# The output projection of a windowed attention, from fp32 to three f32r products

## The diff under test

OT and WoT each get a high part (rounded to f32r by a ScalarE copy) and a low part (the difference, by VectorE for OT in every tile and by GpSimd for the weight once). The projection becomes, for each of four slices of 128 channels, high x high, high x low and low x high.

```diff
-        OT = s.sb("OT", [P, HP * P])
+        OThi, OTlo = s.sb("OThi", [P, HP * P], F32R), s.sb("OTlo", [P, HP * P], F32R)
+        Wohi, Wolo = s.sb("Wohi", [P, HP, C], F32R), s.sb("Wolo", [P, HP, C], F32R)
...
             # GpSimd, once, behind the low part of the QKV weights
+            pool.wait_ge(wohi_made, 1)
+            pool.tensor_tensor(flat(Wolo[:]), flat(WoT[:]), flat(Wohi[:]).bitcast(F32), ALU.subtract).then_inc(wolo_made, 1)
...
             act.activation(flat(Whi[:]), flat(Wst[:]), ACT.Copy).then_inc(split, 1)
+            act.wait_ge(w_loaded, 16)
+            act.activation(flat(Wohi[:]), flat(WoT[:]), ACT.Copy).then_inc(wohi_made, 1)
             act.wait_ge(turned, 1)
             act.activation(S[:], ps[2][:, 0:SEG], ACT.Copy).then_inc(split, 1)
...
                         act.wait_ge(pv_done, b * TB + u + 1)
-                        act.activation(OT[:], bank_v[:], ACT.Copy).then_inc(oT_made, 1)
+                        act.activation(OThi[:], bank_v[:], ACT.Copy).then_inc(oT_made, 1)
...
                 for t in range(TB + 3):
                     v = t - 3
+                    if v >= 0:
+                        dve.wait_ge(oT_made, b * TB + v + 1)
+                        dve.tensor_tensor(OTlo[:], bank_v[:], OThi[:].bitcast(F32), ALU.subtract).then_inc(oTlo_made, 1)
...
             pe.wait_ge(wlo_made, 1)
-            pe.wait_ge(w_loaded, 16)
+            pe.wait_ge(wolo_made, 1)
...
                         i = b * TB + v
-                        pe.wait_ge(oT_made, i + 1)
+                        pe.wait_ge(oTlo_made, i + 1)
...
                         for p in range(HP):
-                            ins = pe.matmul(bank_o[:, 0:C], OT[:, P * p:P * (p + 1)], WoT[:, p], start=(p == 0), stop=(p == HP - 1))
+                            for n, (o, w) in enumerate(((OThi, Wohi), (OThi, Wolo), (OTlo, Wohi))):
+                                ins = pe.matmul(bank_o[:, 0:C], o[:, P * p:P * (p + 1)], w[:, p],
+                                                start=(p == 0 and n == 0), stop=(p == HP - 1 and n == 2))
                         ins.then_inc(projected, 1)
```

More of the change, by code:

```diff
@@ L614, in windowed_attention @@
         pv_done, oT_made = s.sem("w_pv"), s.sem("w_oT")
+        oTlo_made, wohi_made, wolo_made = s.sem("w_oTlo"), s.sem("wohi_made"), s.sem("wolo_made")
         projected, z_made, out_made = s.sem("w_projected"), s.sem("z_made"), s.sem("out_made")
```

## The program it belongs to

```python
def local_attn(x, Wqkv, Wout):          # x: layer-normalised, (4, 1024, 256)
    q, k, v = jnp.split(x @ Wqkv.T, 3, axis=-1)      # 8 heads of 64
    ...                                  # windows of 64 tokens, each sees itself and its two neighbours
    attn = jax.nn.softmax(sim, axis=-1)
    o = jnp.einsum('bhnij,bhnjd->bhnid', attn, ve)
    o = o.transpose(0, 2, 3, 1, 4).reshape(b, n, H * DH)   # 512 channels
    return o @ Wout.T                    # 512 -> 256
```

## Where the time went without the edit

| | us |
|---|---|
| runs: median (lowest to highest) | 979.1 (975.36 to 988.06) |
| profiled execution, its time | 973.83 |
| its span | 972.0 |
| PE busy | 862.3 (89%) |
| PEld busy | 731.1 (75%) |
| DVE busy | 513.7 (53%) |
| ACT busy | 541.0 (56%) |
| POOL busy | 257.3 (26%) |
| mean granted TensorE clock | 0.957 of full |

### Profiler output for the unedited kernel

How to read it: one execution, slowest core, us unless ns; L and a number is a source line. 1 busy time by engine, 2 the same in 40 slices (tenths; PEclk the granted TensorE clock), 3 DMA queues, 4 the chain that set the end, 5 groups by cost and what they waited for, 6 DMA issues and landing times. The chain is left out here.

```text
span 972.0 us, 20438 instructions
## 1 busy us (share of the span) xinstructions
PE 862.3 (89%) x7222; PEld 731.1 (75%) x7222; DVE 513.7 (53%) x1454; ACT 541.0 (56%) x2125; POOL 257.3 (26%) x208
## 2 busy tenths in 40 slices
PE   4889989998999993898999989998998999698985
PEld 3689978997998982676887778776887678566644
DVE  2557757767766666434453344535766645434422
ACT  2678767857876872456554564554553466343312
POOL 3023313313322333013230224202440146431000
PEclk9999999999999997799999989999999999899976
DMA  9500100000000012000010001100010032100000
GB/s 267 175 26 25 41 16 22 33 33 11 32 33 12 33 34 71 1 1 12 24 45 12 1 12 34 45 1 1 29 39 23 1 115 66 61 23 6 5 6 5
DMA packets 31684, 34.89 MB, mean 36 GB/s; under 512 B 4145, under 2 KB 29809, under 8 KB 31601
## 3 DMA queue, kind: packets, MB, share of 16 engines
q1 hardware_dynamic: 29920, 30.80, 9.8%
q0 software_dynamic: 960, 2.62, 0.9%
q10 hardware_dynamic: 720, 0.39, 0.2%
HBM read 16.50 MB, written 13.11 MB: 30 GB/s over the span
## 5 line engine op out<-in xcount | busy, mean ns | idle before, releaser
L276 ACT ACTIVATE cross_probs<-psum,cross_mx 128x77 f32<-128x77 f32 x512 | 159.1, 360 | 57.4 <-DVE cross_mx L355 57.2
L711 POOL TENSOR_TENSOR window_E<-window_E,window_wrc 128x768 f32<-128x768 f32 x64 | 92.6, 1466 | 274.5 <-DVE window_wrc L1076 267.6
L779 ACT ACTIVATE window_E<-psum,window_wmx 128x192 f32<-128x192 f32 x256 | 104.8, 435 | 80.5 <-DVE window_wmx L1026 80.5
L202 POOL TENSOR_TENSOR cross_probs<-cross_probs,cross_rc 128x1232 f32<-128x1232 f32 x32 | 72.3, 2261 | 231.1 <-DVE cross_rc L396 231.1
L276 ACT ACTIVATION_READ_ACCUMULATOR cross_probs<-psum,cross_mx 128x1 f32 x512 | 124.0, 242 | 0.0
L510 PE MATMUL psum<-cross_Uhi,cross_pThi 128*128 128x256 f32 x320 | 93.2, 291 | 7.8 <-DVE cross_pTlo L363 7.8
L510 PE MATMUL psum<-cross_Uhi,cross_pTlo 128*128 128x256 f32 x320 | 90.5, 283 | 0.0
L510 PE MATMUL psum<-cross_Ulo,cross_pThi 128*128 128x256 f32 x320 | 90.5, 283 | 0.0
L1168 PE MATMUL psum<-window_ysplit,window_Whi 128*128 128x512 f32 x256 | 78.9, 414 | 5.0 <-DVE window_ysplit L852 2.6
L510 PEld LDWEIGHTS psum<-cross_Uhi,cross_pThi 128*128 128x128 f32 x320 | 60.9, 190 | 9.5 <-issue 6.7
L1026 DVE TENSOR_REDUCE window_wmx<-psum 128x4 f32<-128x768 f32 x64 | 59.6, 955 | 15.7 <-PE psum L1204 14.0
(11 more groups left out here) (248 smaller groups left out, 2025.2 us busy)
## 6 DMA issues: line engine op xcount, KB each, us to landing
all_XR<-x SPq DMA_DIRECT2D x4, 1024.0 KB, 12.8
x_rows<-cross_x1b SPq DMA_DIRECT2D x32, 128.0 KB, 1.7
all_XR<-cross_x1b SPq DMA_DIRECT2D x32, 128.0 KB, 2.0
z_rows<-all_XR SPq DMA_DIRECT2D x32, 128.0 KB, 1.7
out<-window_outb SPq DMA_DIRECT2D x32, 128.0 KB, 1.7
window_Wst<-WqkvT SPq DMA_DIRECT2D x1, 1536.0 KB, 6.4
cross_WqT<-xWqT SPq DMA_DIRECT2D x1, 1024.0 KB, 17.7
cross_Wo<-xWo SPq DMA_DIRECT2D x1, 1024.0 KB, 12.2
```

What stands on the lines that cost most here:

```text
L202: pool.tensor_tensor(pr, pr, cols(rc[:, t % 2], M), ALU.mult).then_inc(probs_made, 1)
L276: ins = act.activation(probs[:, t % 4, at], banks_s[j][:, M * hd - c0:M * (hd + 1) - c0], ACT.Exp, bias=mx[:, t % 2, hd:hd + 1], accum_out ...
L711: pool.tensor_tensor(e, e, cols(rc[:, t % 2, 4 * g:4 * g + 4], 3 * W), ALU.mult).then_inc(probs_made, 1)
L779: ins = act.activation(E[:, t % 3, h], head_bank(h), ACT.Exp, bias=mx[:, t % 2, h:h + 1], accum_out=sm[:, t % 2, h:h + 1])
```

## On the chip

Run time went up by 1.9%.

| | before | after |
|---|---|---|
| median of the runs, us | 978.22 (975.06 to 988.06, 6 runs) | 998.23 (991.43 to 1005.97, 6 runs) |
| ratio, 95% interval | | 1.0192 (1.0141 to 1.0244) |
| profiled execution, its time | 973.83 | 1005.97 |
| its span | 972.0 | 1004.2 |
| PE busy | 862.3 | 876.4 |

The change makes the kernel about 1.9% slower, some 19 us. The execution that was profiled is the longest of its six and has the lowest granted clock of them (0.933; the others 0.935 to 0.949), so its trace shows 32 us where the runs' medians differ by 20.

A forecast was written before the change was run, and what follows sets the result against it. TensorE was taken to bound the windowed stage. The terms, -9.3 + 6.0 + 0.6 + 1.6 + 1.0, summed to -0.1 us, nothing; beside a median of 979.1 us the likeliest time was put at 977 us, range 968 to 987.

The forecast's parts named there:

- The products' gain: Projection in the windowed stage: twelve f32r products take 1.44 us against 1.73 us in fp32, saving 9.3 us over 32 tiles.
- In the middle of a batch row ... the wait is hidden: Mid-row tiles: TensorE scores the next tile and transposes during VectorE's subtraction, so its wait was expected to cost nothing.
- The row ends: Last projection of a row: starts 2.0 us later in each of three rows, 6.0 us, and about 0.6 us in the last.
- The two projections ahead of the last: In each row, the two projections before the last lose perhaps 0.2 us each, 1.6 us in all.
- The subtraction at 0.589 us: VectorE's subtraction of 128x512 from PSUM, for the attention output's low half, was priced at 0.589 us.
- The stage's start: Ahead of the windowed stage: GpSimd gets 2.2 us of extra work, of which 1 us was put on the path.
- The way to the slower side: Every tile: VectorE's extra 0.59 us delays maxima, then exponentials; with row ends about 998 us; slower by over 2%: chance 0.05.

## Afterwards

### Why the forecast of no change was wrong

The main cause: a VectorE subtraction of 0.69 us, which makes the low half of the attention output in every tile, delays what stands behind it in VectorE's order, and at the row ends it comes late itself. With it and its wait taken out, and TensorE's twelve f32r products kept, the kernel took 0.9996 times the time of the kernel before (0.9944 to 1.0049); with it and fp32 products it took 1.0304 times (1.0223 to 1.0384); the change itself took 1.0192 times. The forecast was 977 us with 987 us as its upper end; the runs gave 998.2 us.

The granted clock of TensorE divides the loss roughly. At nearly the same clock the change took 991.4 us (at 0.949) where the kernel before took 979.0 us (0.948), and 999.2 us (0.939) where that took 987.1 us (0.940). So some 12 of the 19 us are there at equal clock. The rest goes with a lower clock, 0.941 in the mean of the change's six runs and 0.945 in twenty runs of the kernel before. This is an estimate, as the clocks of the six runs in the table's column of before are not known and single runs are compared.

- **The products' gain, 0.29 us a tile, 9.3 us in 32 tiles.** In a steady tile of the first two rows, where TensorE is the limit, the size came out: 8.50 to 8.20 us. But the twelve products took 1.53 us, not 1.44, as the first stands 0.20 to 0.22 us ahead of the second, and the fp32 time of 1.73 us came from a tile near the row's end; there the gain was 0.20 us, and the 0.3 us of the steady tiles come from fp32 products that took 1.81 us. It was wrong to count the gain in all 32 tiles. In the third row no part of it arrives even without the subtraction (8.17 us a tile before, 8.17 after), since the next transposes wait for ScalarE; in the fourth row 7.59 went to 7.41 us without the subtraction and to 7.55 with it.
- **"In the middle of a batch row ... the wait is hidden".** This is the step that failed. The forecast asked whether TensorE waits for the subtraction. But for one projection of the first two rows it hardly does in the middle of a row; yet what stands behind the subtraction in VectorE's order comes later. In the first two rows that costs nothing, as VectorE would be waiting there for TensorE's sum. In the third, the routing's bisection follows, then the maxima, the exponentials and TensorE's transposes, a chain without slack: 8.17 us a tile became 9.60, and the row 8.8 us longer (49.8 to 58.6), of which 1.9 us are the row end and 6.9 us the middle that was put at nothing. The subtraction's 0.69 us grew to 1.43 us a tile because it pushed a 128x4 step of the bisection, which has both of its inputs in SBUF, into a second multiply of GpSimd, whose end it then waited for. With the subtraction moved behind the bisection's candidate and compare steps the tile took 8.77 us.
- **The row ends, 2.0 us each.** Right in size: the last two projections of the first three rows went from 5.12 to 6.99 us apart. Left out was what the gap does to TensorE's clock. Behind the first row's gap of 2.33 us the granted clock was 0.50, that is 1.2 GHz, from 516 to 524 us, where it was 1.00 before. Adding (1 - granted clock) x 2 us over windows of 2 us, from 406 us to the stage's end, gives 6.8 us before, 23.9 us in the change and 8.5 us without the subtraction, in one execution each: 17 us of clock, of which only the part in which TensorE limits counts as time. The change's trace is an unlucky one here: with the same row ends and the subtraction moved in the third row alone, the sum was 13.7 us. With the last tile of each row freed of the subtraction the sum was 8.5 us, the ratio 1.0117 (1.0046 to 1.0189), and the time some 6 us less than the change at the same granted clock of 0.944, which is what the gaps alone account for.
- **The two projections ahead of the last, 0.2 us each.** Too small for one of them: the forecast did not see that in rows 1 and 2 the subtraction stands behind the routing's renewal, which waits for ScalarE. Instead of 0.2 us, 1.2 us were lost there. The fifth and sixth projection went from 6.98 to 8.16 us apart, and to 6.75 us with the subtraction ahead of the renewal.
- **The subtraction at 0.589 us.** It took 0.692 us. The 0.589 us were a mean over two shapes; a third of the instructions were half as wide, and the median of them all was 0.677 us.
- **The stage's start, 1 us.** 1.9 us: GpSimd's subtraction for the weight held up a VectorE step of one column for 2.12 us, and without it the stage started on time.
- **The way to the slower side, 998 us by a delay of the maxima in every tile.** The mechanism is the true one, but in one row of four; the rest of the loss is gaps and clock. That its 998 us met the measured 998.2 us is luck: it counted 0.59 us in 32 tiles, where the runs show 1.43 us in the tiles of one row. It lay outside the stated range, for want of a look at the third row's order.

In the trace of the change against that of before the 28.1 us up to the last projection (839.23 to 867.33) divide so: 3.7 us up to the first projection, 2.5, 2.9, 8.8 and 1.4 us within the four rows, and 8.7 us from a row's last projection to the next row's first. Of the edited lines these last stretches hold only that one projection and the next tile's first subtraction, and 14.7 us of lost clock by the sum above, where there were 1.7 us before. With the subtraction moved in the third row alone they were 2.9 us longer than before, with 9.9 us of lost clock; so most of the 8.7 us is taken to be the clock. Another 4 us lie behind the stage, where no line is edited.

Of the waits of VectorE for GpSimd the Trainium skill, page "SBUF — State Buffer", section "SBUF: two separate sides", says that the two share one port pair as an exclusive lock for a whole instruction, which VectorE needs when it has two SBUF inputs. The traces agree: the 128x4 step, with two SBUF inputs, ended at 736.06 us and GpSimd's multiply at 736.05; the 128x1 step at 391.14 + 2.12 = 393.26 and GpSimd's subtraction at 390.91 + 2.34 = 393.25.

### What to carry to other kernels

Work given to an engine that is half idle has to be placed, not only counted: read what stands behind it in that engine's order, in every variant of the loop, since the slack of one batch row says nothing of another's. A shorter matmul pays only in the tiles in which TensorE is the limit. Price an instruction from its own shape, not from a mean marked with further forms, and add to a gap of TensorE a range for the clock, which may fall behind it and in some executions does not.

### What the runs showed of the hardware

- A VectorE operation on 128x4 or 128x1 elements with both inputs in SBUF took 0.16 us alone, and 1.34 or 2.12 us when it came while GpSimd worked on SBUF: it ended within 0.02 us of GpSimd's instruction. The subtraction, with one input in PSUM, kept its 0.68 to 0.69 us in all 32 tiles. A small step's cost here depends on which of GpSimd's instructions it falls into: 0.69 us more ahead of it became 1.43 us.
- An idle stretch of TensorE of 2.33 us at the end of a batch row was followed by 1.2 GHz for some 3 to 10 us in 14 of 15 cases (three rows in each of five traces that have the subtraction at the row end), and one of 2.51 us at the next row's start likewise; ones of 0.33 and 1.64 us at the same places of the kernel before were not. Length alone does not decide: behind 2.44 us at 502.27 us of the changed kernel the clock stayed full until the next gap, at 515.11 us. The Trainium skill, page "TensorE: Matmul & The Clock Gate", section "What's actually happening", has the clock set by how busy the array has been recently, with 1.2 GHz as its level when idle; the granted clock of 0.50 in these windows agrees with that level.
- Executions of one kernel differ by what clock they get: the changed one took 991.4 us at a mean granted clock of 0.949 and 1006.0 us at 0.933, the one before 975.3 us at 0.954 and 990.7 us at 0.935. A difference of 6 us between two kernels is seen only when executions at the same clock are compared.
